# Moving the first front turn of a self attention into the last two turns of the cross attention before it (one core)

## The chip, the cores and the metric

The kernel runs on one core of a Trainium2 chip. The metric is the device time of one execution in microseconds. TensorE is called PE below, its weight loads PEld, VectorE DVE, ScalarE ACT, GpSimd POOL, and SyncE, which here only issues transfers, SP.

## The reference, cut to what matters

Two transformer layers over x of shape (8, 256, 256), with a context of shape (8, 256, 192) for the cross attentions. The change lies at the boundary between the first two lines.

```
x = x + xattn0(layernorm(x), ctx)        # 8 heads of 64, softmax(q k^T / 8) v, projection Wo + bo
x = x + ffn0(layernorm(x))               # y = layernorm(x); y + msa(layernorm(y)*ln1_w + ln1_b), then a top-1 mixture of 8 experts
x = x + xattn1(layernorm(x), ctx)        # one head of 256
x = x + ffn1(layernorm(x))               # top-3 mixture of 15 experts and a shared one

def msa(x):                              # 16 heads of 16
    q, k, v = split(x @ w_qkv)
    return softmax(q k^T / 4) v @ w_proj
```

`ffn0` gets a plain layer norm of x and norms that again (with ln1_w and ln1_b), so each batch of the self attention begins with two norms, one on the result of the other.

## The kernel before, in words

The kernel is a sequence of blocks; at the end of each block all engines meet, and the next block starts only then. Here it is `cross0` (the first cross attention), then `self0` (self attention), then routing and experts, and the same again for the second layer. Inside a block each engine has its own list of instructions, runs it strictly in the order in which it is written, and waits on semaphores that count what the others have finished.

Both attentions are software pipelines over the 8 batches. The unit is a turn. In turn b an engine does the heads of batch b (scores, maximum, exponential, transposes, the product with v), the front of batch b+1 (norm, projections) and the tail of batch b-1 (output projection, sum into x). Turn -1 has only a front, turn B-1 = 7 has heads and a tail but no front, and turn B = 8 has only a tail.

`cross0` divides a turn into four groups g = 0..3 of two heads. On PE a group is: scores of two heads (`pe_S2`, L271), then twice a transpose (`pe_T`, L252) and a product with v (`pe_PV`, L294) of earlier heads, then two side slots s = 2g and 2g+1 (`pe_side`), in which fronts and tails lie: L337 is the output projection. On DVE a group is: two maxima (`dve_M`, L409), two subtractions that form the low parts of the transposed probabilities (`dve_R`, L415), the division by the sums (`dve_F`, L423 and L426), then the side slots (`dve_side`: L449 evicts transposed attention, L453 adds the output to x). On ACT: evictions of the transposes (`act_C`, L369), exponentials (`act_E`, L362), and side slots. The exponential of a head waits for its maximum on DVE; the scores of group g wait for the exponentials of group g-1, because there are two score banks.

`self0` has 16 slots per turn, one for each head. Its front for batch f is a chain: statistics and norm of x into z (`dve_first_stats`, `dve_first_norm`), statistics and norm of z into xn, both with a power on POOL in the middle (`ln_power`, L149); transposes of xn on PE (slot 5, L823) and their eviction with ln1_w and ln1_b on ACT (L914); q projection (slot 6, L833), split into three 16-bit parts by ACT (L920), DVE (L999, L1001) and POOL (L1082); the same for k (slot 8; L833, L924, L1005, L1007); v projection (slot 10, L841, evicted in L928 and L1010). All of these projections use one PSUM bank, `f_ps`, which is bank 6. SP then writes the parts to DRAM (`sp_front`, L1099 and L1103) and, when all have landed, reads them back as the operands of the scores in two halves of 8 heads (L1118 and L1121). The scores (`pe_S`, L781) of a half wait for its four reads.

The statement that ties the two POOL steps to the others in `self0` is

```
pool.tensor_copy(m["dest"], m["tokens"]...).then_inc(ones_set, 1)      # L1150
pe.wait_ge(ones_set, 3)                                                 # and the same on dve
```

While `cross0` runs, POOL issues 25 large DRAM writes out of z (`fill_slots`, L479), which preset the buffers of the experts; `self0` may write z only after they have landed (semaphore `zero_fill`). In the trace the two weight regions w1 and w2 have one name, `w_all`, and all eight PSUM banks are `bank`.

Of the kernel before, what the change touches and what calls it, by code (L numbers as in the profile page):

```python
# [28 lines left out]
F16 = mybir.dt.float16  # L29
# [117 lines left out]
def ln_power(pool, ln, nth):  # L147
    pool.wait_ge(ln["var_ready"], nth + 1)
    pool.tensor_tensor(ln["rstd"], ln["var"], ln["power"], ALU.pow).then_inc(ln["rstd_ready"], 1)  # L149


def build(nc, a, out):
    ctx = ExitStack()
    with ctx:
# [47 lines left out]
        m["router"] = [router(m, which) for which in range(2)]  # L202
        cross0(nc, a, m)
        self0(nc, a, m)
        route(nc, a, m, 0)
# [8 lines left out]

def cross0(nc, a, m):

# [125 lines left out]
    def pe_turn(pe, b, par, front, heads, tail):  # L342
        for g in range(n // 2):
            if heads:
                pe_S2(pe, b, par, g)
            for i in range(2):
                if g == 0 and tail:
                    pe_T(pe, b - 1, n - 2 + i)
                if g > 0 and heads:
                    pe_T(pe, b, 2 * g - 2 + i)  # L350
                if g < 2 and tail:
                    pe_PV(pe, b - 1, 1 - par, n - 4 + 2 * g + i)
                if g >= 2 and heads:
                    pe_PV(pe, b, par, 2 * g - 4 + i)
            for i in range(2):
                pe_side(pe, 2 * g + i, b, par, front, tail)

    def act_E(act, b, h):
# [34 lines left out]
    def act_turn(act, b, par, front, heads, tail):  # L393
        act_side(act, 0, b, par, front, heads)
        for g in range(n // 2):
# [7 lines left out]
            for s in (2 * g, 2 * g + 1):  # L403
                if s > 0:
                    act_side(act, s, b, par, front, heads)

    def dve_M(dve, b, h):
# [47 lines left out]
    def dve_turn(dve, b, par, front, heads, tail):  # L455
        for g in range(n // 2):
# [10 lines left out]
            if g >= 2 and heads:  # L467
                dve_F(dve, b, g - 2)
            dve_side(dve, 2 * g, b, par, front, tail)
            dve_side(dve, 2 * g + 1, b, par, front, tail)  # L470

# [33 lines left out]
    with nc.Block(no_gpsimd_drain=True) as block:  # L505
        @block.sync
        def _(sp):
# [22 lines left out]
            for b in range(B):  # L530
                if b + 2 < B:
                    sp.wait_ge(f_job, NF * b + 4)
                    sp.dma_start(ctxT[:, b % 2], a["ctxT"][b + 2]).then_inc(ctx_in[b % 2], 16)

        @block.gpsimd
        def _(pool):
            pool.memset(v1.rearrange("p a g w -> p (a g) w")[:, :, DH0:W], 1.0).then_inc(start, 1)
            pool.memset(v2.rearrange("p a g w -> p (a g) w")[:, :, DH0:W], 0.0).then_inc(start, 1)
            pool.memset(m["power"][:, :], -0.5).then_inc(start, 1)
            pool.memset(m["z"][:, :, 0:D], 0.0).then_inc(start, 1)  # L540
            pool.memset(m["cw"], 1.0).then_inc(start, 1)
# [7 lines left out]
            for b in range(-1, B - 1):  # L549
                pool_turn(pool, b, b % 2, True, b >= 0, b >= 1)  # L550
            pool.wait_ge(bo_added, B)

# [173 lines left out]
def self0(nc, a, m):  # L726
# [17 lines left out]
    p2 = cv.take(P, 4, QT * S, dt=F16)  # L744
    v1 = cv.take(P, 2, QT * H1, W, dt=BF16)
    v2 = cv.take(P, 2, QT * H1, W, dt=F16)
    att = cv.take(P, 2, QT, D)
    xn, zT, attT = cv.take(P, QT, D), cv.take(P, KD, S), cv.take(P, KD, S)
    nmax, rec = cv.take(P, 2, QT), cv.take(P, 2, QT * G)
# [4 lines left out]
    sem = m["sem"]  # L754
    ln = [ln_buffers(m, cv, f"s0_ln{i}_") for i in range(3)]
    (s_full, max_done, exp_done, pt_full, pt_ev, p2_dve, p2_pool, o_done, att_done, rec_ready, ones_set,
# [367 lines left out]
    def turns(eng, turn):  # L1124

        turn(eng, -1, 1, True, True, False, False)
        turn(eng, 0, 0, True, True, True, False)
# [7 lines left out]

    with nc.Block(no_gpsimd_drain=True) as block:
        @block.sync
        def _(sp):
            w2v = m["w2"][:, :].rearrange("p (e n) -> p e n", e=E0)
            for f in range(B):  # L1140
                sp_front(sp, f, f % 2)
                sp.dma_start(w2v[:, f, :], a["w2"][f]).then_inc(m["w2_in"], 16)

        @block.gpsimd
        def _(pool):
            pool.memset(v1.rearrange("p a g w -> p (a g) w")[:, :, DH1:W], 1.0).then_inc(ones_set, 1)
            pool.memset(v2.rearrange("p a g w -> p (a g) w")[:, :, DH1:W], 0.0).then_inc(ones_set, 1)
            pool.wait_ge(m["w_self_in"], 16 * NW)
            pool.wait_ge(m["zero_fill"], 16 * m["fills"])
            pool.tensor_copy(m["dest"], m["tokens"][:, :].unsqueeze(2).to_broadcast([P, NT, 16])).then_inc(ones_set, 1)  # L1150
            ln_power(pool, ln[0], 0)
            turns(pool, pool_turn)
            pool.wait_ge(t_pool, 2 * B)

        @block.tensor
        def _(pe):
            pe.wait_ge(ones_set, 3)
            pe.wait_ge(m["w_self_in"], 16 * NW)
            turns(pe, pe_turn)

        @block.scalar
        def _(act):
            act.wait_ge(m["w_self_in"], 16 * NW)
            turns(act, act_turn)

        @block.vector
        def _(dve):
            dve.wait_ge(ones_set, 3)
            dve.wait_ge(m["w_self_in"], 16 * NW)
            dve.wait_ge(m["route_in"], 16 * 8)  # L1170
            dve_first_stats(dve, 0)
            dve_first_norm(dve, 0)
            turns(dve, dve_turn)

# [824 lines left out]
```

## Time and profile before

| | us |
|---|---|
| median of 3 runs | 1124.63 |
| lowest, highest | 1124.49, 1128.2 |
| profiled execution: its own time | 1126.56 |
| profiled execution: its span | 1124.8 |
| PE busy, share of the span | 950.3, 84% |
| DVE busy | 581.8, 52% |
| ACT busy | 442.6, 39% |
| POOL busy | 344.9, 31% |

The span runs from the first to the last instruction in the trace; what the execution's own time has beyond it (1.76 us) is start and end. The busy shares are means over stages that are bound by different things, so they say little on one boundary. The prediction reads the stretch around it: the end of `cross0` and the start of `self0`.

### The profile page before, as it was taken

To read this page: it belongs to the slowest core of one execution; us is meant where nothing else is said; L and a number is where in the kernel's file an instruction comes from. 1 tells how busy PE (TensorE), PEld (TensorE's weight loads), DVE (VectorE), ACT (ScalarE), POOL (GpSimd) and SP (SyncE) were. 2 spreads that over 40 slices of the span, in tenths; PEclk is the share of its full clock that TensorE was granted. 3 is DMA by queue.
4 is the path that set the end of the run, shared out by engine and by line. 5 is a ranking of instruction groups with operands and counts; after the bars stand their busy time and mean duration, and the time that the engine had idled before them with its cause. 6 is when DMAs were issued, how large, how long until landed. Compare 5 with 4: busy or idle time off the path is not lost. (4 is left out here: it accounts for less than half of the span.)

```text
span 1124.8 us, 23448 instructions
## 1 busy us (share of the span) xinstructions
PE 950.3 (84%) x7994; PEld 803.7 (71%) x7995; DVE 581.8 (52%) x1689; ACT 442.6 (39%) x1000; POOL 344.9 (31%) x368
## 2 busy tenths in 40 slices
PE   6999999974788887888755999997999687999990
PEld 4677777763577776778745999995777574788870
DVE  2656656562578875887840000001587652455555
ACT  2545544440577665767611111110343130333320
POOL 2121111001335552555660111111126560344440
PEclk9999999997788997889857999997999789999995
DMA  7098999001534422443207655513333121344338
GB/s 225 9 338 294 421 424 423 16 2 43 136 100 133 137 79 73 125 137 102 76 34 282 213 187 187 187 52 113 120 137 140 70 101 35 111 129 129 122 99 308
DMA packets 80241, 170.06 MB, mean 151 GB/s; under 512 B 10400, under 2 KB 55856, under 8 KB 74000
## 3 DMA queue, kind: packets, MB, share of 16 engines
q1 hardware_dynamic: 63616, 91.05, 26.1%
q0 software_dynamic: 13632, 73.37, 16.9%
q10 hardware_dynamic: 2896, 4.35, 1.1%
q8 instruction: 61, 1.00, 0.4%
q14 instruction: 36, 0.29, 0.1%
HBM read 83.85 MB, written 84.89 MB: 150 GB/s over the span
## 5 line engine op out<-in xcount | busy, mean ns | idle before, releaser
L1479 POOL DMA_INDIRECT ys<-r_all,to x85 | 81.3, 956 | 269.4 <-DVE r_all L1442 160.3
L1401 PE MATMUL bank<-w_all,r_all 128*128 x616 | 146.9, 380 | 0.0
L900 ACT ACTIVATE r_all<-bank,r_all 128x256 f32<-128x256 f32 x256 | 108.4, 480 | 60.9 <-DVE r_all L951 59.5
L1401 PEld LDWEIGHTS bank<-w_all,r_all 128*128 128x128 f32 x616 | 110.6, 190 | 12.1 <-issue 0.4
L791 PE MATMUL bank<-ident,r_all 128*128 128x128 f32 x512 | 93.6, 313 | 3.9 <-issue 3.9
L951 DVE TENSOR_REDUCE r_all<-bank 128x2 f32<-128x512 f32 x128 | 86.2, 681 | 17.8 <-PE bank L781 17.3
L1442 DVE COPY r_all<-bank 128x256 f32<-128x256 f32 x23 | 9.8, 425 | 162.1 <-PE bank L1401 162.1
L1367 PE MATMUL bank<-r_all,w_all 128*128 128x128 f32 x736 | 87.4, 278 | 4.6 <-DMA w_all<-in_w 4.6
L781 PE MATMUL bank<-w_all 96*128 96x256 bf16 x256 | 56.7, 309 | 41.0 <-ACT r_all L900 27.8
L957 POOL TENSOR_TENSOR r_all<-r_all 128x512 f16<-128x512 f32 x64 | 76.4, 1195 | 43.2 <-ACT r_all L907 43.2
L1367 PEld LDWEIGHTS bank<-r_all,w_all 128*128 128x128 f32 x736 | 85.5, 195 | 5.1 <-issue 5.0
L907 ACT COPY r_all<-bank 128x512 f32<-128x512 f32 x128 | 75.7, 592 | 26.6 <-PE bank L791 26.2
L149 POOL TENSOR_TENSOR r_all<-r_all,power 128x2 f32<-128x2 f32 x32 | 22.4, 701 | 188.8 <-DVE r_all L131 188.2
L791 PEld LDWEIGHTS bank<-ident,r_all 128*128 128x128 f32 x512 | 73.8, 165 | 7.9 <-issue 4.3
L811 PEld LDWEIGHTS bank<-r_all 128*128 128x128 bf16 (+1 forms) x2048 | 74.0, 100 | 3.9 <-POOL r_all L957 0.8
L1417 ACT ACTIVATE r_all<-bank 128x512 f32<-128x512 f32 x46 | 25.0, 594 | 130.2 <-PE bank L1401 119.5
L1408 ACT COPY r_all<-bank 128x256 f32<-128x256 f32 x85 | 31.8, 374 | 107.6 <-PE bank L1347 103.2
L811 PE MATMUL bank<-r_all 128*128 128x17 bf16 (+1 forms) x2048 | 72.8, 172 | 0.7 <-POOL r_all L957 0.7
L712 POOL DMA_INDIRECT zs<-z_all,slots x64 | 64.0, 1000 | 23.7 <-issue 15.9
L259 PE MATMUL bank<-w_all 96*128 96x256 f32 (+1 forms) x256 | 62.5, 395 | 8.7 <-DMA w_all<-in_wv 7.7
L369 ACT COPY r_all<-bank 128x512 f32<-128x512 f32 x64 | 37.5, 585 | 77.6 <-PE bank L252 75.4
L1380 PE MATMUL bank<-w_all,r_all 128*128 x248 | 66.3, 390 | 0.5 <-ACT r_all L1422 0.5
(199 smaller groups left out, 1831.5 us busy)
## 6 DMA issues: line engine op xcount, KB each, us to landing
zs<-z_all POOLq DMA_DIRECT2D x15, 2304.0 KB, 21.6
w_all<-in_w SPq DMA_DIRECT2D x31, 1024.0 KB, 5.0
zs<-z_all POOLq DMA_DIRECT2D x8, 2112.0 KB, 17.3
r_all<-zs SPq DMA_DIRECT2D x62, 144.0 KB, 2.1
w_all<-in_ew SPq DMA_DIRECT2D x12, 640.0 KB, 5.2
w_all<-k_parts SPq DMA_DIRECT2D x16, 384.0 KB, 4.6
q_parts<-w_all SPq DMA_DIRECT2D x24, 128.0 KB, 2.4
k_parts<-w_all SPq DMA_DIRECT2D x8, 384.0 KB, 2.6
```

Of the source, the lines that this page charges most:

```text
L259: ins = pe.matmul(bank[:, i * S:(i + 1) * S], w[:, k, (mt + i) * P:(mt + i + 1) * P], xT[:, k, :], start=(k == 0), stop=(k == kn - 1))
L712: pool.indirect_dma_start(zs, bass.IndirectOffsetOnAxis(m["slots"][:, t, k:k + 1], 0), m["z"][:, t, 0:width], None)\
L791: ins = pe.transpose(pt_ps[h % 2][:, at:at + P], p[:, h % 2, q, kt * P:(kt + 1) * P], ident[:, :])
L811: ins = pe.matmul(o, lhsT, v[:, par, kt * H1 + h, :], start=(k == 0), stop=(k == 4 * QT - 1))
L900: ins = act.activation(p[:, h % 2, q, :], s_ps[h % 2][:, q * S:(q + 1) * S], ACT.Exp, bias=nmax[:, h % 2, q:q + 1])
L907: act.copy(pT[:, h % 4, :], pt_ps[h % 2][:, :]).then_inc(pt_ev, 1)
L951: dve.tensor_reduce(nmax[:, h % 2, :], s_ps[h % 2][:, :].rearrange("p (q k) -> p q k", q=QT), AX, ALU.max, negate=True).then_inc(max_done, 1)
L957: eng.tensor_tensor(p2[:, h % 4, :], pT[:, h % 4, :], p1[:, h % 4, :, :, 1].rearrange("p k n -> p (k n)"), ALU.subtract).then_inc(done, 1)
L1367: ins = pe.matmul(ps[1 + 2 * p + i // 4][:, i % 4 * P:(i % 4 + 1) * P], w1u[:, u, k, i * P:(i + 1) * P], zT[:, p, k, :], start=(k == 0), s ...
L1380: ins = pe.matmul(h_ps[n][:, 0:HW], zT[:, p, k, :], w1[:, bass.ds(e * (KD * HID) + (k * HID + n * HW), HW)], start=(k == 0), stop=(k == KD ...
L1401: ins = pe.matmul(y_ps[p][:, 0:D], hT[:, p, i, :], w2[:, bass.ds(e * (MK * D) + i * D, D)], start=(i == 0), stop=(i == MK - 1))
L1479: pool.indirect_dma_start(ys, bass.IndirectOffsetOnAxis(m["to"][:, j:j + 1], 0), y[:, u, :], None).then_inc(y_out[u], 16)
```

## The change

The front turn -1 of `self0` no longer has a turn of its own. `self0` now returns two things: `begin`, a set of functions that issue its pieces, and `self_attention`, the block with the other turns. `cross0` calls `begin` in its turns 7 and 8, behind its own side slots; k counts them, 0 to 7 in turn 7 and 8 for the first slot of turn 8. The buffers that these pieces write (v1, v2, xn, zT and two sets of norm buffers) move from the region that `cross0` uses to the end of w1.

```
-        cross0(nc, a, m)
-        self0(nc, a, m)
+        begin, self_attention = self0(nc, a, m)
+        cross0(nc, a, m, begin)
+        self_attention()
...
             for i in range(2):
                 pe_side(pe, 2 * g + i, b, par, front, tail)
+                if isinstance(b, int) and b == B - 1:
+                    begin["pe"](pe, 2 * g + i)
...
+            for i in range(2):
+                dve_side(dve, 2 * g + i, b, par, front, tail)
+                if isinstance(b, int) and b >= B - 1:
+                    if b == B - 1 and g == 0 and i == 0:
+                        dve.wait_ge(t_dve, NTL * 2)
+                    begin["dve"](dve, 2 * g + i + n * (b - (B - 1)))
...
+            begin["sp"](sp)
...
+            begin["ones"](pool)
...
+            begin["pool"](pool)
             pool.wait_ge(bo_added, B)
...
-        turn(eng, -1, 1, True, True, False, False)
         turn(eng, 0, 0, True, True, True, False)
...
+    def begin_pe(pe, k):
+        if k == 3:
             pe.wait_ge(m["w_self_in"], 16 * NW)
+            pe_side(pe, 5, -1, 1, True, False)
+        if k in (4, 5, 6):
+            pe_side(pe, 2 * k - 2, -1, 1, True, False)
...
+    def begin_dve(dve, k):
+        if k == 0:
+            dve.wait_ge(m["zero_fill"], 16 * m["fills"])
+            dve.wait_ge(ones_set, 2)
             dve_first_stats(dve, 0)
+        if k == 1:
             dve_first_norm(dve, 0)
+            dve_side(dve, 0, -1, 1, True, True, False)
+            dve_side(dve, 1, -1, 1, True, True, False)
+        if k == 2:
+            dve_side(dve, 2, -1, 1, True, True, False)
+        if k in (4, 5, 6):
+            dve_side(dve, 2 * k - 2, -1, 1, True, True, False)
+        if k == 7:
+            dve_side(dve, 13, -1, 1, True, True, False)
+        if k == 8:
+            dve_side(dve, 15, -1, 1, True, True, False)
...
+    def begin_pool(pool):
+        ln_power(pool, ln[0], 0)
+        pool_turn(pool, -1, 1, True, True, False, False)
```

`begin_act` takes the slots of `begin_pe`. `begin["sp"]` is `sp_front(sp, 0, 0)`. The copy of L1150 stays at the head of the `self0` block and is still waited for; the two memsets that stood ahead of it are issued at the start of the kernel.

The order of the instructions shows three places. First DVE, from the start of turn 7 to the maxima of its third group. Before:

```order
L409 TENSOR_REDUCE r_all<-bank 128x2 x2
L415 TENSOR_TENSOR r_all<-r_all 128x512 x2
L423 RECIPROCAL r_all<-bank 128x4
L426 TENSOR_TENSOR w_all<-bank,r_all 128x128 x2
L409 TENSOR_REDUCE r_all<-bank 128x2 x2
```

Now, with the line numbers of the changed file (L414 is what was L409, L420 was L415, L428 and L431 were L423 and L426):

```order
L431 TENSOR_TENSOR w_all<-bank,r_all 128x128 x2
L122 BN_STATS w_all<-x_all 128x6 x2
L127 MEMSET w_all 128x1
L129 BN_AGGR w_all<-w_all 128x2 x2
L131 TENSOR_SCALAR w_all<-w_all 128x2
L137 TENSOR_SCALAR z_all<-x_all,w_all 128x256 x2
L1005 MEMSET w_all 128x1
L122 BN_STATS w_all<-z_all 128x6 x2
L127 MEMSET w_all 128x1
L129 BN_AGGR w_all<-w_all 128x2 x2
L131 TENSOR_SCALAR w_all<-w_all 128x2
L414 TENSOR_REDUCE r_all<-bank 128x2 x2
```

The first norm and the statistics of the second stand between the divisions of group 0 and the maxima of group 1. The second norm's last step (L137 again) stands at the end of group 1, behind L454 (which was L449).

Second PE, around the end of group 1 of turn 7. Before:

```order
L252 MATMUL bank<-ident,w_all 128x128 x4
L294 MATMUL bank<-r_all 128x65 x16
L252 MATMUL bank<-ident,w_all 128x128 x4
L294 MATMUL bank<-r_all 128x65 x16
L271 MATMUL bank<-w_all 128x256 x4
```

Now (L253, L272, L295 and L338 are what was L252, L271, L294 and L337; L839, L849 and L857 were L823, L833 and L841):

```order
L253 MATMUL bank<-ident,w_all 128x128 x4
L295 MATMUL bank<-r_all 128x65 x16
L253 MATMUL bank<-ident,w_all 128x128 x4
L295 MATMUL bank<-r_all 128x65 x16
L839 MATMUL bank<-ident,w_all 128x128 x4
L272 MATMUL bank<-w_all 128x256 x4
```

The transposes of xn stand ahead of the scores of group 2.

Third PE, from the end of group 2 to the end of group 3 of turn 7. Before:

```order
L294 MATMUL bank<-r_all 128x65 x16
L252 MATMUL bank<-ident,w_all 128x128 x4
L271 MATMUL bank<-w_all 128x256 x4
L252 MATMUL bank<-ident,w_all 128x128 x4
L294 MATMUL bank<-r_all 128x65 x16
L252 MATMUL bank<-ident,w_all 128x128 x4
L294 MATMUL bank<-r_all 128x65 x16
L337 MATMUL bank<-w_all 128x256 x8
```

Now:

```order
L295 MATMUL bank<-r_all 128x65 x16
L253 MATMUL bank<-ident,w_all 128x128 x4
L849 MATMUL bank<-w_all,r_all 128x256 x8
L272 MATMUL bank<-w_all 128x256 x4
L253 MATMUL bank<-ident,w_all 128x128 x4
L295 MATMUL bank<-r_all 128x65 x16
L253 MATMUL bank<-ident,w_all 128x128 x4
L295 MATMUL bank<-r_all 128x65 x16
L338 MATMUL bank<-w_all 128x256 x4
L857 MATMUL bank<-r_all,w_all 128x256 x4
L338 MATMUL bank<-w_all 128x256 x4
```

The q and the k projection stand directly behind one another ahead of the scores of group 3, and the v projection between the two halves of the output projection. (The trace counts two matmuls where the order counts one f32 instruction.)

## Rows read from the trace of the kernel before

**Rows 1.** Busy time by stretch: turn 7, turn 8, then `self0` before its scores.

```profile
core 0: us, PE busy (x) PEld busy (x) DVE busy (x) ACT busy (x) POOL busy (x), PEclk, DMA share, GB/s
223.44:244.10 20.66, 17.58 (x218) 14.62 (x218) 14.62 (x31) 10.60 (x24) 0.00 (x0) 1.00 0.01 2
244.10:257.50 13.40, 9.81 (x97) 7.99 (x95) 5.31 (x12) 1.17 (x2) 0.00 (x0) 0.87 0.01 2
257.50:287.50 30.00, 10.44 (x29) 7.21 (x30) 8.53 (x30) 2.79 (x5) 5.32 (x8) 0.68 0.30 74
```

**Rows 2.** Timeline of PE, turn -1 of `self0` and the first scores.

```profile
264.28 1.09 PE L823 MATMUL bank<-ident,r_all 128*128 128x128 f32 x4 [7.82 <-DVE r_all L137]
266.55 3.78 PE L833 MATMUL bank<-r_all 128*128 128x256 f32 x8 [1.18 <-ACT r_all L914]
271.83 3.58 PE L833 MATMUL bank<-r_all 128*128 128x256 f32 x8 [1.50 <-DVE w_all L999]
276.90 1.97 PE L841 MATMUL bank<-r_all 128*128 128x256 f32 x8 [1.49 <-DVE w_all L1005]
287.47 1.03 PE L781 MATMUL bank<-w_all 96*128 96x256 bf16 x4 [8.61 <-DMA w_all<-k_parts]
```

**Rows 3.** Timeline of PE in turns 7 and 8 of `cross0`.

```profile
230.93 0.66 PE L294 MATMUL bank<-r_all 128*128 128x65 bf16 x16
232.60 1.13 PE L271 MATMUL bank<-w_all 64*128 64x256 f32 x8 [1.01 <-ACT w_all L362]
...
237.12 1.13 PE L271 MATMUL bank<-w_all 64*128 64x256 f32 x8 [0.46 <-ACT w_all L362]
...
240.56 3.70 PE L337 MATMUL bank<-w_all 128*128 128x256 f32 x16
...
249.65 0.63 PE L252 MATMUL bank<-ident,w_all 128*128 128x128 f32 x4 [1.49 <-DVE w_all L449]
251.06 5.41 PE L337 MATMUL bank<-w_all 128*128 128x256 f32 x16 [0.78 <-DVE w_all L449]
```

**Rows 4.** Timeline of DVE in turn 7.

```profile
228.03 0.49 DVE L426 TENSOR_TENSOR w_all<-bank,r_all 128x128 f32<-128x128 f32 x2
229.14 1.29 DVE L409 TENSOR_REDUCE r_all<-bank 128x2 f32<-128x512 f32 x2 [0.62 <-PE bank L271]
...
232.97 0.68 DVE L449 TENSOR_SCALAR w_all<-bank 128x512 f32<-128x512 f32 x1
```

**Rows 5.** Timeline of DVE: end of `cross0`, then the two norms.

```profile
256.50 0.69 DVE L453 TENSOR_TENSOR x_all<-bank,x_all 128x512 f32<-128x512 f32 x1 [5.50 <-PE bank L337]
258.52 0.75 DVE L122 BATCH_NORM_STATS2 r_all<-x_all 128x6 f32<-128x256 f32 x2 [1.33 <-POOL z_all L1150]
...
260.58 0.74 DVE L137 TENSOR_SCALAR z_all<-x_all,r_all 128x256 f32<-128x256 f32 x2 [0.82 <-POOL r_all L149]
...
262.43 0.17 DVE L131 TENSOR_SCALAR r_all<-r_all 128x2 f32<-128x2 f32 x1
263.40 0.74 DVE L137 TENSOR_SCALAR r_all<-z_all,r_all 128x256 f32<-128x256 f32 x2 [0.80 <-POOL r_all L149]
```

**Rows 6.** Timeline of POOL at the block boundary.

```profile
257.56 0.37 POOL L1146 MEMSET r_all<- 128x64 bf16 x1 [54.65 <-POOLq L505]
...
258.10 0.39 POOL L1150 COPY z_all<-tokens 128x256 f32<-128x256 f32 x1
```

**Rows 7.** Timelines of DVE and SP: end of the split of k, the read-back.

```profile
276.79 0.43 DVE L1007 CAST w_all<-w_all 128x512 bf16<-128x512 f32 x1
...
285.29 0.60 SPq L1121 DMA_DIRECT2D w_all<-k_parts  x1
```

**Rows 8.** Busy time of PE by stretch (PE busy, PEclk, DMA share, GB/s), by granted clock.

```profile
251.50:254.80 3.30, 3.30 (x10) 0.53 0.00 0
...
287.50:295.20 7.70, 6.33 (x29) 0.50 0.84 207
264.20:275.30 11.10, 8.34 (x20) 0.51 0.04 13
```

## What the change is predicted to do

> **What bounds the kernel now.** I read first the busy times by stretch [rows 1]. Turn 7 of `cross0` keeps PE busy 17.58 of 20.66 us at full clock, turn 8 9.81 of 13.40 us, but the 30.00 us between the end of `cross0` and the first scores of `self0` hold only 10.44 us of PE work, at a granted clock of 0.68. What is to be seen there is a hole in which every engine is mostly idle. The timeline of PE in it [rows 2] names the waits: 7.82 us for two norms on DVE, 1.18, 1.50 and 1.49 us for evictions and splits between the projections, 8.61 us for the reads of the parts from DRAM. That chain is the whole content of turn -1. Nothing else in the kernel runs beside it, so a microsecond taken out of it is a microsecond of the end, as long as what it is moved behind does not grow as much. So the question is: by how much do turns 7 and 8 grow?
>
> The timeline of PE in these turns [rows 3] shows few gaps: 1.01 us ahead of the scores of group 2, 0.46 us ahead of those of group 3, 1.49 and 0.78 us in turn 8. They are small against what is brought in, so most of the new PE work lengthens the turns.
>
> **The change step by step.** I work with times of this trace and follow the shifts.
>
> *The first norms, on DVE, turn 7.* They stand behind the division of group 0, which ends at 228.52, and ahead of the maxima of group 1, which now start at 229.14 [rows 4]. From the start of the first statistics (258.52) to the end of the second variance (262.60) the chain took 4.08 us, with one wait for POOL of 0.82 us in it [rows 5]. POOL has nothing to do at that time (it idles 54.65 us up to 257.56 [rows 6]), so I take the same 4.08 us. The maxima of group 1 then start at 232.60, 3.46 us late, and with them the exponentials, for which DVE's further steps wait. The last step of that group on DVE ended at 233.65 [rows 4]; shifted, at 237.11, and behind it comes the second norm's last step, 0.74 us [rows 5], so 237.85, less up to 0.7 us where DVE waited for ACT in this group and no longer has to. PE has been done with its part of group 1 at 231.6 [rows 3] and stands at the transposes of xn until about 237.5: an idle time of 5.9 us that is new. The transposes start 0.14 us behind the norm [rows 2, 5] and take some 0.55 us at full clock (1.09 at half). The scores of group 2 start at 238.1 where they started at 232.60: **+5.5 us**. Its bounds are 4.0 (3.46 and the transposes) and 6.5.
>
> *q and k projection.* At full clock 16 matmuls of this size took 3.70 us [rows 3], so eight take 1.85. Both use bank 6, so between them stands the same wait as before, 1.50 us [rows 2], and no other PE work is written between them to cover it. The gap of 0.46 us ahead of group 3 is used up: 1.85 + 1.50 + 1.85 - 0.46 = **+4.7 us**. The maxima of group 3 come behind the split of k, under a microsecond late, and the output and v projections that follow on PE (5.5 us) hide that.
>
> *v projection.* Between the halves of the output projection, no wait: **+1.85 us**.
>
> *Turn 8.* The norm for batch 1 stands on DVE between its two last divisions, on the way to the last transposes, for which PE already waits 1.49 us [rows 3]: 0.74 us, **+0.7 us**. The statistics ahead of it fall mostly in the time in which DVE waits for ACT.
>
> *PE's clock.* After short gaps of 1.49 and 0.78 us the granted clock fell to 0.53 for 3.3 us (the half of the two levels, 1.2 GHz) [rows 3, 8], and 16 matmuls took 5.41 us, not 3.70: 1.7 us lost. After the long idle time ahead of 264.28 it stayed at 0.51 for 11.1 us, because short waits went on, with 8.34 us of busy PE in it, so at most half of that, 4.2 us, was lost [rows 8]. The new 5.9 us hold lies between the two in length, followed by dense groups and one gap of 1.50 us. Bounds 0 and 4.2; I take the middle, **+2.3 us**. The Trainium skill, "TensorE: Matmul & The Clock Gate", section "HAM oscillation — how this bites in real kernels", says that an idle PE between bursts of matmuls falls back to half clock, and that this recurs where each burst is followed by a wait. By that rule a hold in the middle of a busy turn costs clock too, and the term is not nothing; the fall at 251.5 in rows 8 agrees.
>
> The sum is 5.5 + 4.7 + 1.85 + 0.7 + 2.3 = 15.05 us of growth. The last instruction of `cross0` on DVE ended at 257.19 [rows 5] and would end at 272.2.
>
> *The boundary.* POOL started 0.37 us after that end; the copy it still does takes 0.39 us and DVE went on 0.03 us behind it [rows 5, 6]. Without the memsets ahead of it the scores start 0.8 us behind the end, at 273.0, not at 287.47: 14.5 us earlier. The two memsets at the kernel's start lie on POOL beside first loads and cost nothing I can place; uncovered they would cost under 1 us by their own length (0.37 us for the one shown [rows 6]).
>
> *The transfers.* The split of k ended 1.81 us behind the k projection (277.22 against 275.41), the scores started 10.25 us behind that split, and SP issued the last read-back 8.67 us behind it [rows 2, 7]. The k projection now ends near 237.12 + 5.5 + 4.7 + 2.3 = 249.6, the split at 251.4, the data is there at 261.7 and SP is free at 260.1. The end of `cross0` at 272.2 covers both by over 10 us; the 8.61 us of waiting for the reads disappear. If that cover were gone each us beyond it would be paid in full. DRAM is quiet at that time: 2 GB/s [rows 1].
>
> *The first heads of self attention* ran 7.7 us at half clock after the hole, with 6.33 us of PE work in it [rows 8]. Now only some 1.5 us of idle PE lie ahead of them. At most 3.2 us are to be had; the heads go through DVE and ACT in turn, whose steps do not depend on PE's clock, so I take **0.5 us** more gain.
>
> Together: 14.5 + 0.5 = 15.0 us. Made against the profiled span, 1124.8 - 15.0 = 1109.8, and 1.76 us outside it as before. The profiled execution (1126.56) was 1.93 us above the median, so against the median 1124.63 the forecast is **1109.6 us**.
>
> **The rivals.**
>
> *A. The hold costs nothing.* If PE had other work or DVE's chain were short enough, 5.5 us would shrink to the 0.55 us of the transposes and the clock would stay full: growth 7.8 us, gain 22, time 1102.4. For it: DVE is busy 14.62 of 20.66 us in turn 7, so there is room on average [rows 1]. Against it: the order puts the chain ahead of maxima that are needed at once.
>
> *B. The clock stays low.* If after the hold each gap renews the low clock to the end of turn 8, as it did for 11.1 us after 264.2, PE has some 24 us of work left there (half of turn 7's 17.58, the 5.55 of projections, turn 8's 9.81 [rows 1]); a third of it at half clock beyond what is counted adds 8 us: gain 7 to 12, time about 1115. For it: that stretch. Against it: the gaps of 0.46 to 1.01 us in turn 7 left the clock at 1.00 [rows 1, 3]. The cited page counts such repeated falls as a failure of its own; it would give this rival's time.
>
> *C. Slower: the wait for the DRAM writes.* DVE now waits for `zero_fill` in the middle of turn 7, at 228.5, with the maxima of group 1 queued behind it, and so ACT and PE. Before, that wait stood behind the end of `cross0`. Its price is every microsecond by which the writes land later than 228.5. It decides from 243.5 on: there it has eaten 15 us. Writes landing at 250 would give 1131. Against it: from 223.44 on the queues move 2 GB/s [rows 1], so the writes are over before.
>
> *D. The change doesn't do what it says*: the chain is in `cross0`, but the scores still wait, for reads that land late or for SP. Gain then under 7 us, 1118 or more. Against it: the cover of over 10 us above.
>
> **Chances.** Forecast (gain 12 to 18) 0.57; A and what lies towards it (over 18) 0.14; B (7 to 12) 0.18; D and shifts of clock later in the self attention 0.08; C 0.03. The range of the forecast alone is 1106.6 to 1112.6. From 1103 to 1117 lie the forecast, most of A's side and B's. A measurement of this kernel tells about 0.5%, 5.6 us, from no change. Faster by more than that: 0.93; within: 0.04; slower: 0.03.
>
> **What would show it.** In the changed profile: the scores of `self0` start near 273, within 1.5 us behind the last DVE step of `cross0`, with no wait for k parts; an idle PE of 5 to 6 us in the middle of turn 7, released by the norm on DVE (L137); one gap of 1.5 us between q and k projection; granted clock under 1 in turn 7 somewhere behind the hold; turn 7 about 14 us longer. The prediction is wrong if PE does not wait for the norm (A), if the clock is 0.5 through turn 8 (B), if DVE waits at the first statistics (C), or if the self attention's own turns change in length.

## The result: 1108.59 us, 16.4 us less than before, and the profile after

| | before | changed |
|---|---|---|
| median | 1124.95 us (4 runs) | 1108.59 us (4 runs, 1107.28 to 1110.85) |
| ratio of the runs | | 0.9859, 95% interval 0.9841 to 0.9876 |
| profiled execution: span | 1124.8 us | 1109.1 us |

The forecast was 1109.6 us, the range 1103 to 1117.

The timeline of PE of the changed kernel (start, duration, engine, line, operation, count, idle before and its releaser) through turns 7 and 8 of `cross0` to the first scores of `self0`. It answers to [rows 2, 3]:

```profile
223.78 1.13 PE L272 MATMUL bank<-w_all 64*128 64x256 f32 x8
...
237.51 1.09 PE L839 MATMUL bank<-ident,w_all 128*128 128x128 f32 x4 [5.59 <-DVE w_all L137]
238.53 2.08 PE L272 MATMUL bank<-w_all 64*128 64x256 f32 x8
...
243.85 1.89 PE L849 MATMUL bank<-w_all,r_all 128*128 128x256 f32 x8
247.24 1.97 PE L849 MATMUL bank<-w_all,r_all 128*128 128x256 f32 x8 [1.50 <-DVE w_all L1015]
249.14 1.13 PE L272 MATMUL bank<-w_all 64*128 64x256 f32 x8
...
257.83 0.60 PE L253 MATMUL bank<-ident,w_all 128*128 128x128 f32 x4
...
263.79 0.63 PE L253 MATMUL bank<-ident,w_all 128*128 128x128 f32 x4 [1.89 <-DVE w_all L454]
265.20 5.41 PE L338 MATMUL bank<-w_all 128*128 128x256 f32 x16 [0.79 <-DVE w_all L454]
272.24 0.61 PE L797 MATMUL bank<-w_all 96*128 96x256 bf16 x4 [1.62 <-POOL z_all L1208]
```

The hole of 30 us is gone. The first scores start at 272.24, not at 287.47, and wait for POOL's copy, no longer for DRAM. In its place stand the hold of 5.59 us in turn 7 and the 1.50 us between the projections.

DVE in turn 7 (rows that answer to [rows 4, 5]): the first statistics start right behind the division of group 0, the maxima of group 1 only behind the second variance, and PE's transposes follow the last row's norm.

```profile
228.78 0.74 DVE L122 BATCH_NORM_STATS2 w_all<-x_all 128x6 f32<-128x256 f32 x2
...
232.68 0.17 DVE L131 TENSOR_SCALAR w_all<-w_all 128x2 f32<-128x2 f32 x1
232.75 1.28 DVE L414 TENSOR_REDUCE r_all<-bank 128x2 f32<-128x512 f32 x2
...
236.64 0.72 DVE L137 TENSOR_SCALAR w_all<-z_all,w_all 128x256 f32<-128x256 f32 x2
```

SP (issues only) has the last read-back out at 259.70:

```profile
259.10 0.60 SPq L1137 DMA_DIRECT2D w_all<-k_parts  x1
```

That is 11.6 us before the end of `cross0`, which DVE closes at 271.34 with this row:

```profile
270.65 0.69 DVE L458 TENSOR_TENSOR x_all<-bank,x_all 128x512 f32<-128x512 f32 x1 [5.50 <-PE bank L338]
```

Term by term, with both timelines set on the start of turn 7 (223.44 before, 223.78 after: the changed kernel is 0.34 us later before anything of the change has run):

| term | forecast | measured, and how |
|---|---|---|
| hold, to the scores of group 2 | +5.5 | +5.6 (238.53 - 232.60 - 0.34) |
| q and k projection with their gap, to the scores of group 3 | +4.7 | +6.1 with the low clock in it (249.14 - 237.12 - 0.34, less 5.6) |
| v projection, to turn 8 | +1.85 | +1.7 (257.83 - 244.09 - 0.34, less 11.7) |
| norm in turn 8, to the last projection | +0.7 | +0.4 (PE waits 1.89 us, not 1.49) |
| PE's clock | +2.3 | in the first two rows; the busy hold below gives 1.9 (0.5 of it in the first row, 1.4 in the second) |
| sum | 15.05 | 13.8 |
| end of `cross0` to the scores | 0.8 | 0.90 (271.34 to 272.24) |
| first heads, to the transposes of slot 5 | -0.5 | -0.45 (7.70 us, not 8.15) |

Here 244.09 is the start of turn 8 on PE in the kernel before. The granted clock of PE in the changed kernel in the 4.9 us behind the hold, and in the last projection of `cross0` (stretch, its length, PE busy, PEclk, DMA share, GB/s; compare [rows 8]):

```profile
237.50:242.40 4.90, 4.87 (x32) 0.53 0.00 0
265.20:270.61 5.41, 5.41 (x16) 0.68 0.00 0
```

**Where the rest of the difference lies.** The scores start 15.2 us earlier, the span ends 15.7 us earlier, and between these the lead moves. It can be followed on one POOL instruction, the sum of x and the attention in each tail (L1085 before, L1101 after): it ran at 341.05 and 325.79 in the first such turn (15.3 us lead), at 410.66 and 395.41 in the third, at 452.23 and 435.68 in the fourth (16.6), at 521.40 and 504.58 (16.8), and at 577.54 and 558.32 in the last (19.2). The expert stage gave 3.5 us back; some 1.5 of these are its first tile of 32 matmuls (L1367 before, L1424 after), which took 6.69 us, not 5.24, and the rest was not followed. In the times just told two things are odd. The first: from the third to the fourth the kernels take 41.6 and 40.3 us, where the other full turns take 34.3 to 35.1. On PE of the kernel before that turn reads:

```profile
420.19 1.04 PE L871 MATMUL bank<-r_all 128*128 128x8 f32 x8
425.23 0.61 PE L781 MATMUL bank<-w_all 96*128 96x256 bf16 x2 [4.01 <-issue]
425.63 0.85 PE L791 MATMUL bank<-ident,r_all 128*128 128x128 f32 x3
430.41 0.48 PE L791 MATMUL bank<-ident,r_all 128*128 128x128 f32 x1 [3.93 <-issue]
```

And in the changed kernel:

```profile
408.28 0.61 PE L797 MATMUL bank<-w_all 96*128 96x256 bf16 x2 [3.73 <-ACT r_all L916]
408.68 0.64 PE L807 MATMUL bank<-ident,r_all 128*128 128x128 f32 x2
413.59 0.58 PE L807 MATMUL bank<-ident,r_all 128*128 128x128 f32 x2 [4.28 <-issue]
```

Two gaps of some 4 us each, at the start of turn 4, which is the second pass of the hardware loop of `self0`, released by no other engine in the kernel before. In the changed kernel the first is put down to ACT, but ACT's instruction (L916, 405.54) ended at 406.38, and PE went on only at 408.28. So 7.9 us of idle PE before and 6.2 us after have no releaser. The prediction did not reckon with them. The stall cancels between these two kernels but for 1.3 us, and the experiments had to deal with it.

The second: the step from the sixth to the seventh tail took 32.89 us before and 30.22 us after (521.40 to 554.29, 504.58 to 534.80), which is the last 2.7 us of the lead. In it the kernel before has a DVE subtraction that started just behind POOL's of the same line and took twice its usual time, and PE then waits for the division behind it:

```profile
542.00 1.04 POOL L957 TENSOR_TENSOR r_all<-r_all 128x512 f16<-128x512 f32 x1 [1.35 <-ACT r_all L907]
542.06 1.52 DVE L957 TENSOR_TENSOR r_all<-r_all 128x512 f16<-128x512 f32 x1
...
544.33 0.75 PE L849 MATMUL bank<-ident,r_all 128*128 128x128 f32 x4 [1.61 <-DVE r_all L969]
```

In the changed kernel DVE's subtraction came ahead of POOL's, and PE has no such wait:

```profile
524.51 0.68 DVE L973 TENSOR_TENSOR r_all<-r_all 128x512 f16<-128x512 f32 x1
524.98 1.10 POOL L973 TENSOR_TENSOR r_all<-r_all 128x512 f16<-128x512 f32 x1 [1.89 <-ACT r_all L923]
```

The change does not decide on this. Of the thirteen kernels in this document five have the slow subtraction (1.52 or 1.53 us), the wait of 1.61 us and a step of 32.7 to 32.9 us: the kernel before, the same padded, and three forms of the changed one (transfers left where they were, 22 narrow matmuls, all of it). The other eight have neither, and their step takes 30.2 to 31.0 us.

### The profile page after: what moved, and what is told of

Read it like the earlier page. It is cut to its first block and busy times, and to the rows that moved or that the text cites. A ratio compares the mean times of both kernels' runs of the same rounds, so it can differ in the third digit from the quotient of the medians.

```text
span 1109.1 us, 23452 instructions
## 1 busy us (share of the span) xinstructions
PE 946.8 (85%) x7994; PEld 801.8 (72%) x7995; DVE 579.0 (52%) x1689; ACT 443.2 (40%) x1000; POOL 346.0 (31%) x368
## 5 line engine op out<-in xcount | busy, mean ns | idle before, releaser
L916 ACT ACTIVATE r_all<-bank,r_all 128x256 f32<-128x256 f32 x256 | 108.8, 482 | 64.4 <-DVE r_all L967 62.9
L807 PE MATMUL bank<-ident,r_all 128*128 128x128 f32 x512 | 90.4, 305 | 4.3 <-issue 4.3
L1424 PE MATMUL bank<-r_all,w_all 128*128 128x128 f32 x736 | 88.9, 281 | 5.0 <-DMA w_all<-in_w 5.0
L1424 PEld LDWEIGHTS bank<-r_all,w_all 128*128 128x128 f32 x736 | 87.0, 197 | 5.4 <-issue 5.4
L923 ACT COPY r_all<-bank 128x512 f32<-128x512 f32 x128 | 76.0, 594 | 22.6 <-PE bank L807 21.8
L807 PEld LDWEIGHTS bank<-ident,r_all 128*128 128x128 f32 x512 | 71.1, 160 | 7.8 <-issue 4.5
L827 PEld LDWEIGHTS bank<-w_all,r_all 128*128 128x128 bf16 (+1 forms) x2048 | 73.5, 99 | 3.9 <-POOL r_all L973 0.8
L827 PE MATMUL bank<-w_all,r_all 128*128 128x17 bf16 (+1 forms) x2048 | 72.6, 172 | 0.8 <-POOL r_all L973 0.7
L253 PE MATMUL bank<-ident,w_all 128*128 128x128 f32 x352 | 55.3, 283 | 11.7 <-ACT r_all L372 9.7
## 6 DMA issues: line engine op xcount, KB each, us to landing
zs<-z_all POOLq DMA_DIRECT2D x8, 2112.0 KB, 17.3
```

The source lines that it names most:

```text
L807: ins = pe.transpose(pt_ps[h % 2][:, at:at + P], p[:, h % 2, q, kt * P:(kt + 1) * P], ident[:, :])
L827: ins = pe.matmul(o, lhsT, v[:, par, kt * H1 + h, :], start=(k == 0), stop=(k == 4 * QT - 1))
L916: ins = act.activation(p[:, h % 2, q, :], s_ps[h % 2][:, q * S:(q + 1) * S], ACT.Exp, bias=nmax[:, h % 2, q:q + 1])
L923: act.copy(pT[:, h % 4, :], pt_ps[h % 2][:, :]).then_inc(pt_ev, 1)
L1424: ins = pe.matmul(ps[1 + 2 * p + i // 4][:, i % 4 * P:(i % 4 + 1) * P], w1u[:, u, k, i * P:(i + 1) * P], zT[:, p, k, :], start=(k == 0), s ...
```

## Experiments

All on the changed kernel unless said otherwise. Ratios are to the kernel before, run beside it on the same chip.

### Leaving the transfers where they were

```
-            begin["sp"](sp)
...
-                    if f:
-                        sp_front(sp, f, f % 2)
+                    sp_front(sp, f, f % 2)
```

> The changed kernel, but the write and read-back of the q and k parts of batch 0 stays at the head of the self attention's block; norms, projections and splits stay in the cross attention. My theory: the transfers were covered only because they were moved too. Six writes issued in some 3.1 us, about 2 us to land, first half of the reads 2.65 us to issue and 4.7 to land: the scores start some 12 us behind the block's start instead of 0.9, so about 11 us of the gain are lost, time about 1120 us. Rival: only the 8.6 us that PE waited for the reads before are lost, about 1117. Rival: the transfers were no part of the gain, 1109.

Measured: 1120.35 us, ratio 0.9966 (0.9949 to 0.9982), 11.8 us above the changed kernel. Its timelines of SP and PE:

```profile
271.59 0.35 SPq L1114 DMA_DIRECT2D q_parts<-w_all  x1
```

```profile
284.00 1.01 PE L796 MATMUL bank<-w_all 96*128 96x256 bf16 x4 [13.50 <-DMA w_all<-k_parts]
```

12.4 us pass from the first write's issue to the scores, and the scores start at 284.00, not at 272.24: 11.8 us later. So of the 16.4 us gain nearly 12 are due to the transfers alone: writes and reads that nothing covered, now behind turn 8. The 8.6 us of waiting that the profile before put down to DMA [rows 2] understates it, because there the first writes ran beside the k and v projections. The norms and projections, moved alone, bring only the other 4 to 5 us (the kernel before took 1125.08 us beside this one).

### Filling the hold

```
         if k == 3:
             pe.wait_ge(m["w_self_in"], 16 * NW)
+            for _ in range(11):
+                pe.matmul(f_ps[:, 0:D], w["wq"][:, 0, 0:P], w["wk"][:, 0, :], start=True, stop=True)
             pe_side(pe, 5, -1, 1, True, False)
```

> The changed kernel with 11 more f32 matmuls of 128x256 on PE, about 5.1 us, put where PE waits for the second norm in turn 7; their result is overwritten unread. If the low clock behind the hold comes from the idle PE and costs what I read (0.5 us in the transposes, 1.4 us up to the scores of group 3), the transposes take 0.6 us instead of 1.09, the granted clock stays 1 and the scores of self attention start 1.9 us earlier: 1106.7 us. Rival: the clock falls regardless, or the added work runs past the norm and costs as much as it saves: 1108.6 or up to 1109.5.

Measured: 1101.59 us, ratio 0.9796 (0.9764 to 0.9828): 7 us less, far more than expected. PE, then the granted clock:

```profile
230.50 5.00 PE L1155 MATMUL bank<-r_all 128*128 128x256 f32 x22
236.16 0.66 PE L839 MATMUL bank<-ident,w_all 128*128 128x128 f32 x4 [0.67 <-DVE w_all L137]
...
245.95 1.14 PE L272 MATMUL bank<-w_all 64*128 64x256 f32 x8
...
262.46 6.17 PE L338 MATMUL bank<-w_all 128*128 128x256 f32 x16 [0.79 <-DVE w_all L454]
270.25 0.61 PE L797 MATMUL bank<-w_all 96*128 96x256 bf16 x4 [1.62 <-POOL z_all L1210]
```

```profile
236.10:245.95 9.85, 8.01 (x72) 1.00 0.05 15
```

In turn 7 it does what was expected: full clock, transposes in 0.66 us, and the scores of group 3 start 23.43 us behind the start of turn 7 (222.52 here), not 25.36: 1.9 us. That is the price of the low clock behind the hold. But in turn 8 the low clock came earlier and lay on more work: the last projection took 6.17 us, not 5.41, and the transposes ahead of it 1.07. The scores are only 0.73 us closer to the start of turn 7. Most of the rest, 5.1 us, lies in turn 4 of the self attention (35.1 us from the third tail to the fourth, not 40.3), where this kernel has no stall; another 1.3 us lie ahead of turn 7, which starts at 222.52 and not at 223.78. The stall had to be separated.

### Only more instructions

Two kernels with 11 matmuls of 8 columns in place of 256: one is the kernel before, with them at the head of `self0`, where PE waits for the norms, the other the changed kernel, with them in the hold.

```
+            for _ in range(11):
+                pe.matmul(f_ps[:, 0:E0], w["wq"][:, 0, 0:P], w["gw"][:, 0, :], start=True, stop=True)
```

> The kernel before the change, with 11 f32 matmuls of 8 columns more on PE at the head of the self attention's block, where PE waits 7.8 us for the norms; their result is overwritten unread. In the kernel before and in the changed one PE stands still for some 8 us at the start of turn 4 of the self attention, the second pass of its loop, in two gaps that end in nothing but issue; in the runs with 11 more matmuls (busy hold) or with peeled turns it does not, and the instruction queue carries fewer packets. Theory: these gaps are the refill of PE's instructions at the loop's way back, and whether it is needed depends on how many instructions stand ahead of the loop, not on the change. Then this kernel loses the two gaps and takes about 1118 us, with 52 or so packets on the instruction queue q8. Rival: the gaps have to do with the filled hold or the clock; then 1125.

Measured: 1118.5 us, ratio 0.9949 (0.9923 to 0.9975).

> The changed kernel with the same 11 narrow matmuls on PE, put ahead of the transposes of xn where PE waits anyway; they are too short to fill the wait. Theory of the refill: as many instructions ahead of the loop as in the busy hold, so the stall at turn 4 is gone: 1101 to 1103 us. The low clock behind the hold stays: transposes 1.09 us, scores of group 3 of turn 7 as late as in the changed kernel. Against the padded kernel before, the change is then worth the same 15 us as without padding. Rival: the busy hold won through PE's clock, and this one stays at 1108.

Measured: 1101.25 us, ratio 0.9791 (0.9771 to 0.981). PE still idles for half of the hold and the clock behind it is low, as in the changed kernel:

```profile
230.54 2.60 PE L1155 MATMUL bank<-r_all 128*128 128x8 f32 x22
236.21 1.11 PE L839 MATMUL bank<-ident,w_all 128*128 128x128 f32 x4 [3.06 <-DVE w_all L137]
```

Both lose the stall at turn 4, and both pages count 52 packets on the instruction queue. The rows of that queue, kernel before, then padded:

```profile
q8 instruction: 61, 1.00, 0.4%
```

```profile
q8 instruction: 52, 0.85, 0.3%
```

So the busy hold won 6 us by its number of instructions, not by PE's clock. And at equal padding the change is worth 0.9791/0.9949 = 0.984, 17.3 us, against 0.986 unpadded: its own effect is the same with the stall and without, within the intervals of both.

Three kernels with other numbers of the same narrow matmuls, each timed in one execution only:

> The changed kernel with 3 narrow matmuls on PE in the hold of turn 7, not 11. Theory of the refill: the stall at turn 4 of the self attention depends on where the loop lies in PE's instructions, so a few instructions may already do it. The hold and the boundary stay as they are. Either the stall of some 8 us at turn 4 is there, 1108 us and 61 packets on the instruction queue, or it is not, 1101 us and fewer packets; a time between would speak against the refill as one all-or-nothing event.

Measured: 1108.71 us, 61 packets, and in the waits of PE one stall of 9.7 us (engine and line, released by, us in total, times, longest):

```profile
PE bank L797 <- issue: 9.7, 1, 9.7
```

> The same with 6 narrow matmuls: again 1108 us with the stall and 61 packets, or 1101 without. If 3 are enough, 6 are too, by the theory.

Measured: 1102.69 us, 52 packets, no such wait over 0.2 us.

> The same with 22 narrow matmuls, about 5.2 us on PE, which still end before the norm does. If the place of the loop decides, twice the padding can bring the stall back (1108 us) or leave it gone (1101 us); if any added work on PE ahead of the loop removes it, it is gone here too. With it PE hardly idles in the hold, so if columns do not matter the clock stays full and 1.9 us more are won up to the scores of group 3.

Measured: 1103.18 us. The 61 packets are back, but the longest wait released by issue is 0.4 us, and the turn takes 36.6 us where the changed kernel with 6 or 11 takes 35.1. A part of the stall is there under another name: a gap of 4.03 us at 405.61 is put down to ACT, whose instruction had ended at 403.40, so 2.2 us of it have no releaser (with 11 matmuls PE goes on 0.06 us behind the same instruction). So the number of instructions decides on the extra packets, and not monotonically; how long PE stalls with the same 61 packets differs, against the all-or-nothing reading. Its hold was full, and yet the clock behind it was granted at half (PE busy, PEclk, DMA share, GB/s):

```profile
231.78:237.60 5.82, 5.82 (x51) 0.84 0.01 1
237.60:242.50 4.90, 4.90 (x33) 0.50 0.00 0
```

The transposes took 1.09 us; the 1.9 us did not come. In turn 8 it had the full clock in the last projection (3.72 us).

### Norms in turn 6

First the hardware loop of `cross0` has to end one pass earlier, with turns 5 and 6 written out:

```
-        with eng.Fori(1, B // 2 - 1) as i:
+        with eng.Fori(1, B // 2 - 2) as i:
             turn(eng, i * 2 + 1, 1, True, True, True)
             turn(eng, i * 2 + 2, 0, True, True, True)
+        turn(eng, B - 3, 1, True, True, True)
+        turn(eng, B - 2, 0, True, True, True)
```

> The changed kernel with turns 5 and 6 of the first cross attention written out instead of being the second pass of the hardware loop; nothing else differs. It is the base of runs that place work in turn 6. Theory and rivals alike expect the changed kernel's time within noise, 1108.6 us plus or minus 2, with the same 5.6 us idle PE in turn 7. If leaving the loop earlier costs or gives something, it shows here as over 2 us.

Measured: 1099.88 us, ratio 0.9779 (0.9746 to 0.9811). The expectation missed by 8.7 us. In the traces 5.2 of these are the missing stall at turn 4 (turn of 35.1 us, not 40.3), 1.7 the last projection of `cross0` at full clock (3.72 us, not 5.41), and 1.1 lie ahead of turn 7 (it starts at 222.73, not 223.78). The instruction queue carries 56 packets, here and in the three kernels built on this one. The hold stands as before (5.58 us). It is the base for the next two.

```
+    DVE_AT = {-2: ("first", "norm", 0, 1), -1: (2,), 4: (6,), 5: (8,), 6: (10,), 7: (13,), 8: (15,)}
```

The keys are side slots counted from the start of turn 7 (-2 is slot 6 of turn 6), "first" and "norm" the first norm's two halves, numbers the slots of `dve_side`.

> As the peeled kernel, but both norms of batch 0 are placed in the last group of turn 6, where DVE waits 5.66 us for the output projection, instead of turn 7; the projections stay. My theory (the hold is DVE's norm chain in front of the maxima of group 1): PE no longer waits for the norm, transposes cost 0.6 us ahead of group 2 minus the 1.01 us gap there, the clock stays full: 5.6 + 1.4 us less, about 1101.6 us. Rival: the chain now delays the addition of the output to x and the first maxima of turn 7, and the hold only moves: 1106 to 1109.

Measured: 1097.48 us, ratio 0.9756 (0.9723 to 0.979), 2.4 us below its base where the theory wanted 7 (its absolute number, 1101.6 us, was drawn from the changed kernel's layout, whose stall this one doesn't have). PE:

```profile
230.82 0.63 PE L841 MATMUL bank<-ident,w_all 128*128 128x128 f32 x4
232.00 1.14 PE L272 MATMUL bank<-w_all 64*128 64x256 f32 x8 [0.55 <-ACT w_all L365]
...
241.20 1.14 PE L272 MATMUL bank<-w_all 64*128 64x256 f32 x8
...
257.26 5.41 PE L338 MATMUL bank<-w_all 128*128 128x256 f32 x16 [0.78 <-DVE w_all L454]
264.29 0.61 PE L799 MATMUL bank<-w_all 96*128 96x256 bf16 x4 [1.62 <-POOL z_all L1204]
```

The hold is gone; from the start of turn 7 (222.84) to the scores of group 3 it takes 18.4 us, in its base 25.4 (222.73 to 248.08): the 7.0 us of the theory, 5.6 of hold and 1.4 of clock. Then 1.7 us go back at once, because here the last projection falls on the low clock, and by the last tail of the self attention the lead over the base is down from 5.2 to 3.4 us. The mechanism is shown, its worth at the end less so.

### q and k projection apart

```
+    PE_AT = {3: (5,), 4: (6,), 6: (8,), 7: (10,)}
```

> The peeled kernel, with the k projection of batch 0 moved from right behind the q projection to the end of group 3 of turn 7, and the v projection behind it at the end of the turn. Theory: the 1.50 us in which PE waits for the split of q disappears, and the gap of 0.46 us ahead of group 3 may come back: scores of the self attention 1.0 to 1.5 us earlier than in the peeled kernel, about 1098.7 us. Rival: the wait moves between k and v projection and nothing is won: 1099.9. The transfers end later by 5 us and stay covered.

Measured: 1105.24 us, ratio 0.9832 (0.9814 to 0.9851), slower than its base, though the profiled execution's span (1101.0 us) is its base's. The wait of 1.50 us is gone, and turn 7 lasts 32.4 us (222.87 to 255.29), in the base 34.0; but the last projection of `cross0` took 6.62 us at low clock against 3.72, so the scores came 1.8 us later:

```profile
263.18 6.62 PE L338 MATMUL bank<-w_all 128*128 128x256 f32 x16 [0.78 <-DVE w_all L454]
```

The equal spans say little: the profiled execution of the base was the slowest of its four (1102.6 us), this one's the fastest (1102.87 us). What of the distance of the medians is the clock, and what else, is open.

### All of it

The norms in DVE's wait of turn 6, transposes, q and k projection each at the end of another group of turn 7, the norm of batch 1 in DVE's waits for them, the v projection in PE's wait of turn 8, and the copy of the row numbers ahead of the block.

```
+    PE_AT = {1: (5,), 3: (6,), 5: (8,), 11: (10,)}
+    DVE_AT = {-2: ("first", "norm", 0, 1, 2), 3: (13, 6), 5: (15, 8), 14: (10,)}
```

> All of it together, on the peeled kernel: both norms of batch 0 in DVE's wait at the end of turn 6, transposes, q and k projection at the ends of groups 0, 1 and 2 of turn 7, so that each fills a gap and none waits for the last; the norm of batch 1 in DVE's waits for the q and k projections; the v projection in turn 8, where PE waits 1.9 us; the copy of the row numbers on POOL inside the cross attention. Theory: turns 7 and 8 then grow by 0.55 + 1.85 + 1.85 less gaps of some 1.5 us and by 0.4 for v, about 3 us instead of 13.8; with the copy gone from the head 0.4 us more. Against the run with the norms in turn 6 (1097.5) the scores start 5 to 6 us earlier: about 1092 us. Rival: what is won before the self attention is given back by the clock and the queues behind it, as a part was in that run: 1095 or more.

Measured: 1089.16 us, ratio 0.9695 (0.9671 to 0.9718): the fastest kernel here, 19.4 us below the changed one. PE:

```profile
226.75 0.60 PE L841 MATMUL bank<-ident,w_all 128*128 128x128 f32 x4
...
230.82 1.97 PE L851 MATMUL bank<-w_all,r_all 128*128 128x256 f32 x8
...
236.63 1.89 PE L851 MATMUL bank<-w_all,r_all 128*128 128x256 f32 x8
...
249.32 1.97 PE L859 MATMUL bank<-r_all,w_all 128*128 128x256 f32 x8
251.13 0.60 PE L253 MATMUL bank<-ident,w_all 128*128 128x128 f32 x4
252.52 3.72 PE L338 MATMUL bank<-w_all 128*128 128x256 f32 x16 [0.78 <-DVE w_all L454]
257.51 0.60 PE L799 MATMUL bank<-w_all 96*128 96x256 bf16 x4 [1.27 <-PEq L516]
```

None of the moved work waits for anything on PE. From the start of turn 7 (222.84) to the scores it takes 34.7 us; in the changed kernel 48.5. Of these 13.8 us, 11.5 lie in turn 7 (22.6 us, not 34.0): 7.0 of hold and low clock, 1.5 of the gap between the projections, 1.7 of the v projection moved out, and 1.2 of small gaps that are now filled. The other 2.3 lie in turn 8 up to the scores (12.1 us, not 14.4) although it now holds the v projection: that stands in PE's wait, the last projection keeps the full clock (3.72 us, not 5.41), and with the copy gone PE starts 1.27 us behind it, not 1.62. The 5.6 us that the time gained beyond these 13.8 are about the size of the missing stall (its fourth turn takes 34.5 us, not 40.3); against that stands the step to the seventh tail with 32.8 us, not 30.2, and the rest was not followed.

## Why the prediction was right

*The hole is the bound and its chain can be moved*: this held. The scores start 0.90 us behind the end of `cross0`.

*The hold of PE by the norm chain*: right in cause and size (5.59 us idle, released by L137; +5.6 for +5.5, or 5.1 without the 0.5 of low clock in the transposes), and shown by taking it away (7.0 us with its clock). Rival A is out.

*q and k projection*: the gap stood at 1.50 us; the 0.46 us ahead of group 3 were used up.

*v projection and the norm in turn 8*: 1.7 for 1.85 and 0.4 for 0.7; the statistics and a part of the norm ran into waits of DVE that were there anyway.

*The clock*: forecast 2.3 us, measured 1.9 with a filled hold. The Trainium skill's rule ("TensorE: Matmul & The Clock Gate", "HAM oscillation — how this bites in real kernels"), by which a wait between bursts costs clock, is what 0.53 in the row at 237.50 shows, and 11 wide matmuls in the hold kept the clock at 1.00. That the idle time alone sets it is not shown: with the hold filled by narrow matmuls the clock behind it was 0.50 all the same. And treating it as a fixed price was too simple: in the runs above the last projection of `cross0`, the same 16 matmuls behind the same wait of 0.8 us, took 3.72, 5.41, 6.17 or 6.62 us. It differed even between the changed kernel (5.41 us) and the one with peeled turns (3.72 us), whose turns 7 and 8 are the same code; what sets where the low clock falls was not tried apart. Rival B, a low clock through turn 8, did not come: the q projection already ran in 1.89 us.

*The transfers*: rival D is out. It was right that they were covered (SP free at 259.70 for a forecast of 260.1) and that the loss of cover is paid in full (11.8 us). What the prediction did not say is that they are the larger part of the gain.

*The wait for `zero_fill`* (rival C) cost nothing: DVE went from its division to the statistics without a gap.

*What failed*: the claim that only turns 7 and 8, the boundary and the first heads change. The prediction named a change in length of the self attention's own turns as a sign that it is wrong, and two of them did: the turn with the stall (41.6 to 40.3 us) and the step to the seventh tail (32.9 to 30.2 us). The lead grew from 15.2 to 19.2 us inside the self attention and 3.5 us went back in the experts, which no term held. That these two nearly cancel is luck; without it the forecast gain of 15.0 us would not lie so close to the 15.7 us between the two profiled spans. And no rival held the stall at turn 4 of the self attention. It was in the trace of before; moving instructions ahead of that loop could have removed it, and the time would have been about 1101, outside the range. That the changed kernel still has it was luck of its instruction count.

**Open**: why the 61 packets with 22 narrow matmuls cost 1.5 us and with 3 nearly 7, and what decides whether DVE's subtraction starts ahead of POOL's in the step to the seventh tail. The wait of 1.61 us is the larger part of the 2.7 us there; the granted clock over the step differed too (0.90 before, 0.94 after), and nothing was tried on either.

## What to carry to other kernels

A serial chain at a block's head is cheap to hide even where it is placed badly: it was worth 16 us here with 7 us of self-made waits in it, and nearly 12 of the 16 hung on its transfers. Place each piece where its engine already waits for something else, ask of every piece what stands behind it in that engine's queue, and move its transfers with it. Before crediting a gain of under 1% to an edit (11 unused matmuls alone were worth 5.6 us in the kernel before and 7.3 us in the changed one), compare the long gaps of the later loops and the packets of the instruction queue between the two kernels, and pad one of them if they differ.

## What the runs showed of the hardware that was not expected

PE stood still for 8 us in one turn of a hardware loop, in gaps of 4.0 and 3.9 us released by nothing but issue, with 61 packets on the instruction queue against 52; the turn took 41.6 us and in the padded kernel 34.5. The kernels with peeled turns carried 56 packets and had no stall. In the changed kernel 3 small f32 matmuls ahead of the loop left it (1108.7 us), 6 and 11 removed it (1102.7 and 1101.3 us), 22 brought the packets back and some 2.6 us of the stall (1103.2 us); all but the 11 were timed once. That these packets are PE's instructions being loaded again fits the counts and the gaps; which packets belong to which engine the trace does not show.

A DVE subtraction of 128x512 took 1.52 us where it started 0.06 us behind POOL's of the same line, and 0.68 us where it started 0.47 us ahead of it. That the two engines hinder each other fits all thirteen kernels, but nothing was varied for it.

The granted clock of PE was at half (0.50) for 4.9 us behind a hold in which the trace counts PE as busy for 5.82 of 5.82 us with 22 narrow matmuls. A PE that the profile shows as busy is not by that alone one at full clock; the clock has to be read from its own column.
